# Attention scatter: projection on four 64x64 tiles, subs of 32, 32 and 64 pairs, majors loaded once

### What is the reference?

```python
a = jnp.einsum('bsh,kh->bsk', all_memory, Ur)       # (2048, 50, 64), float32
l = jnp.einsum('bh,kh->bk', last_memory, Wr)
h = jnp.tanh(a + l[:, None, :])
scores = jnp.einsum('bsh,h->bs', h, Vr_w) + Vr_b
probs = jax.nn.softmax(scores, axis=-1)
out = jnp.zeros((B, 5000)).at[jnp.arange(B)[:, None], seq_item].add(probs)
```

### What does the change do?

The projection runs on four 64x64 tiles of TensorE: the two row halves of the input are the two rows of a pair, and the two column halves are steps 0 to 24 and 25 to 49. Each group writes two banks, and one tanh reads both. Subs hold 32, 32 and 64 pairs in nine groups. ScalarE copies the last memory out of PSUM as bfloat16, TensorE subtracts the copy there with a negative identity, twice, and ScalarE copies the three parts. All units of the scatter (twelve) run in row halves, first the three parts of row 0, then those of row 1, and the majors are loaded once for the three. VectorE builds majors for 16 pairs at a time and minors for 32. Items are loaded first, the lead on ScalarE's queue.

```diff
-SUB = 32
-GROUP_S = (13, 13, 12, 12)
+SUB = (32, 32, 64)
+GROUP_S = ((7, 6, 12), (13, 12), (7, 6, 6, 6))
-MAJOR_CHUNK, MINOR_CHUNK = 8, 16
+MAJOR_CHUNK, MINOR_CHUNK = 16, 32
-SIZES = (11, 11, 10) * (SUBS - 1) + (6, 6, 6, 6, 4, 4)
+SIZES = (11, 11, 10, 11, 11, 10, 12, 12, 12, 12, 10, 6)
-OUT_BANKS = 4
+OUT_PAIR = (2, 2, 2, 1, 2, 0, 1, 2, 0, 1, 2, 0)
...
+            def l_matmuls(late):
...
+                for n, b in enumerate(range(BLOCKS)[l_blocks(late)]):
+                    for r in range(2):
+                        ins = pe.matmul(l_ps[HALF * r:HALF * (r + 1), HID * b:HID * (b + 1)], from_blocks[:, r, n, :], w_t,
+                                        start=b == 0, stop=False, skip_group_check=True)
+            def l_less(late, step):
...
+                pe.matmul(l_ps[:, cols], negative[:, step, :], (l_whole, l_second)[step][:, cols], start=False,
+                          stop=step == 1, skip_group_check=True).then_inc(l_full, 1)
...
-                pe.matmul(to, u_t, x[:, u, cols], start=True, stop=False)
+                for half in range(2):
+                    at = X_AT[n] + cols * half
+                    for r in range(2):
+                        row = slice(HALF * r, HALF * (r + 1))
+                        pe.matmul(pair_ps[n % 2][HALF * half:HALF * (half + 1), r, 0:cols], u_t[row, :],
+                                  x[row, at:at + cols], start=True, stop=False, skip_group_check=True)
+            def add_l(n):
...
+                for b in range(SUB[u] // BLOCK):
+                    for r in range(2):
+                        row = slice(HALF * r, HALF * r + PARTS * BLOCK)
+                        to = pair_ps[n % 2][:, r, 0:GROUP_COLS[n]].rearrange("p (s g) -> p s g", g=SUB[u])
+                        ins = pe.matmul(to[:, :, BLOCK * b:BLOCK * (b + 1)],
+                                        l_parts[row, SUB_AT[u] // BLOCK + b, :, :].rearrange("p a k -> p (a k)"),
+                                        eye[row, :].unsqueeze(1).to_broadcast((PARTS * BLOCK, steps, BLOCK)),
+                                        start=False, stop=True, skip_group_check=True)
...
+            def again(to, loaded, moving, stop, row):
+                return pe.add_instruction(mybir.InstMatmult(
+                    name=nc.get_next_instruction_name(), engine=mybir.EngineType.PE,
+                    ins=[pe.lower_ap(moving), pe.lower_ap(loaded, for_matmul_weights=True)], outs=[pe.lower_ap(to)],
+                    start_tensor_calc=False, stop_tensor_calc=stop, ldweights=False, tile_size=(HALF, P),
+                    tile_position=(row, 0)))
...
+                    cols = slice(MINORS * (g - g0), MINORS * (g - g0 + 1))
+                    for r in range(2):
+                        for c in range(PARTS):
+                            tokens = slice(HALF * r, HALF * r + SEQ)
+                            to, hots = pair_ps[pair][:, r, cols], major_hot[tokens, g, :]
+                            if c == 0:
+                                pe.matmul(to, hots, weighted[tokens, g, 0, :], start=True, stop=False)
+                            else:
+                                ins = again(to, hots, weighted[tokens, g, c, :], c == PARTS - 1, HALF * r)
...
 (VectorE's order; before, majors of 8 and minors of 16 pairs, l_others ahead of them)
-            l_others(0, 1)
             item_codes()
-            l_others(1, SUBS)
+            majors(0)
+            majors(1)
+            minors(0)
+            majors(2)
+            majors(3)
+            minors(1)
             maxima(0)
+            majors(4)
             normalise(0)
+            majors(5)
             other_parts(0)
             weigh(0)
+            maxima(1)
             weigh(1)
             weigh(2)
             normalise(1)
+            majors(6)
             other_parts(1)
             weigh(3)
             weigh(4)
             weigh(5)
+            minors(2)
             maxima(2)
+            majors(7)
+            minors(3)
             normalise(2)
             other_parts(2)
+            for i in range(6, UNITS):
+                weigh(i)
```

More of the change, by code:

```diff
@@ L58 @@
 ITEM_STEPS = 5
-IDENT_AT, IOTA_AT, WIDE_AT, PAD_AT = 1, 2, 4, 5
-LEAD_COLS = 3 * P
-BIAS_AT = LAYERS * 32
+NEG_AT, IDENT_AT, IOTA_AT, LAST4_AT, PAD_AT = 5, 6, 7, 8, 9
+FIRST_AT = HID
+LATE_AT = FIRST_AT + 2 * FIRST_BLOCKS * HALF
+LEAD_COLS = LATE_AT + 2 * LATE_BLOCKS * BLOCK
+V_AT = HID
+BIAS_AT = V_AT + LAYERS * 32
 REST_COLS = BIAS_AT + 1
-WARM = 4
-A_BANKS = 2
+WARM = 5
 def sub_of(i):
-    return EDGES[i] // SUB
-def fill_of(i):
-    return 2 * i if i < SPLIT_UNITS else SPLIT_UNITS + i
+    return max(u for u in range(SUBS) if SUB_AT[u] <= EDGES[i])
 def majors_for(i):
@@ L84, in minors_for, with step_of @@
     return -(-EDGES[i + 1] // MINOR_CHUNK)
[L87 to L93, removed]
+def step_of(token):
+    j, m = divmod(token, VALID)
+    b, at = divmod(m, PICKED)
+    t, half = divmod(at, 2)
+    return STEPS * half + SCORE_S * (2 * t + b) + j
 def build(nc, x_drams, item_dram, lead_dram, rest_dram, out_dram):
@@ L99, in sb @@
             return ctx.enter_context(nc.sbuf_tensor(name, shape, dt))
-        def bank(name):
-            return ctx.enter_context(nc.psum_tensor(name, [P, 512], F32))
         def sem(name):
             return ctx.enter_context(nc.semaphore(name))
-        lead = sb("lead", [P, LEAD_COLS])
-        w_t, last, u_t = lead[:, 0:P], lead[:, P:2 * P], lead[:, 2 * P:3 * P]
+        lead = sb("lead", [HID, LEAD_COLS])
+        w_t = lead[:, 0:HID]
+        last_first = lead[:, FIRST_AT:LATE_AT].rearrange("h (r b m) -> h r b m", r=2, m=HALF)
+        last_late = lead[:, LATE_AT:].rearrange("h (q g) -> h q g", g=BLOCK)
+        last4 = sb("last4", [HID, 2, LATE_BLOCKS, HALF])
         rest = sb("rest", [P, REST_COLS])
-        bias = rest[:, BIAS_AT:REST_COLS]
-        zeros = sb("zeros", [P, SUB])
+        u_t, bias = rest[:, 0:HID], rest[:, BIAS_AT:REST_COLS]
+        zeros = sb("zeros", [P, HALF])
         ident = sb("ident", [P, P])
[L114 to L119, removed]
+        eye = sb("eye", [P, BLOCK], BF16)
+        negative = sb("negative", [P, 2, P], BF16)
+        x = sb("x", [P, X_AT[-1]])
+        l_whole = sb("l_whole", [P, BLOCKS * HID], BF16)
+        l_second = sb("l_second", [P, BLOCKS * HID], BF16)
+        l_parts = sb("l_parts", [P, BLOCKS, 2, HID], BF16)
+        h = [sb(f"h{u}", [P, 2, STEPS * SUB[u]]) for u in range(SUBS)]
         iota = sb("iota", [P, P], BF16)
-        iota_wide = sb("iota_wide", [P, WIDTH], BF16)
         item = sb("item", [P, PAIRS], I32)
@@ L140, in build @@
         major_hot = sb("major_hot", [P, PAIRS, P], BF16)
[L141 to L144, removed]
+        minor_hot = sb("minor_hot", [P, PAIRS, MINORS], BF16)
+        weighted = sb("weighted", [P, PAIRS, PARTS, MINORS], BF16)
         out_sb = sb("out_sb", [P, PAIRS * WIDTH])
[L147 to L155, removed]
+        pair_ps = [ctx.enter_context(nc.psum_tensor(f"pair_ps{b}", [P, 2, 512], F32)) for b in range(BANK_PAIRS)]
+        s_ps = ctx.enter_context(nc.psum_tensor("s_ps", [P, 512], F32))
+        misc_ps = ctx.enter_context(nc.psum_tensor("misc_ps", [P, 512], F32))
+        l_ps, warm_ps = pair_ps[2][:, 0, :], pair_ps[2][:, 1, :]
+        t_ps = misc_ps[0:MOST, 0:SCORE_S * STRIPS * PICKED].rearrange("g (j q) -> g j q", j=SCORE_S)
+        p_ps = misc_ps[:, 256:256 + MOST]
         item_loaded = sem("item_loaded")
@@ L159, in build @@
         rest_loaded = sem("rest_loaded")
-        x_loaded = [sem(f"x_loaded{i}") for i in range(len(X_PIECES))]
+        x_loaded = [sem(f"x_loaded{n}") for n in range(len(GROUPS))]
         zeros_ready = sem("zeros_ready")
@@ L227, in _ @@
         def _(pool):
+            pool.memset(negative[:, :, :], 0.0).then_inc(pool_step, 1)
+            pool.wait_ge(pool_step, 1)
             pool.wait_ge(zeros_ready, 1)
-            pool.affine_select(out=ident[:, :].rearrange("p (a b) -> p a b", b=SUB),
-                               in_=zeros[:, :].unsqueeze(1).to_broadcast((P, P // SUB, SUB)),
-                               compare_op=ALU.not_equal, fill=1.0, base=0, pattern=[[-SUB, P // SUB], [-1, SUB]],
+            for d in range(2):
+                for r in range(2):
+                    at, n = HALF * r + BLOCK * (1 + d), BLOCK * (COPIES - 1 - d)
+                    pool.affine_select(out=negative[:, d, at:at + n], in_=zeros[:, 0:n], compare_op=ALU.not_equal,
+                                       fill=-1.0, base=-at, pattern=[[-1, n]], channel_multiplier=1)\
+                        .then_inc(pool_step, 1)
+            pool.wait_ge(pool_step, NEG_AT)
+            pool.affine_select(out=ident[:, :].rearrange("p (a b) -> p a b", b=32),
+                               in_=zeros[:, 0:32].unsqueeze(1).to_broadcast((P, P // 32, 32)),
+                               compare_op=ALU.not_equal, fill=1.0, base=0, pattern=[[-32, P // 32], [-1, 32]],
```

(152 more changed lines are left out.)

343 lines of the change are left out of this document (142 added, 201 removed).

### Where does the old version spend its time?

How to read it: one execution, slowest core, us unless ns; L and a number is a source line. 1 busy time by engine, 2 the same in 40 slices (tenths; PEclk the granted TensorE clock), 3 DMA queues, 4 the chain that set the end, 5 groups by cost and what they waited for, 6 DMA issues and landing times.

```text
span 51.4 us, 2002 instructions; the slowest of 8 cores (49.4 to 51.4 us)
## 1 busy us (share of the span) xinstructions
PE 42.3 (82%) x866; PEld 28.6 (56%) x866; DVE 35.2 (69%) x79; ACT 25.7 (50%) x66; POOL 1.3 (3%) x9
## 2 busy tenths in 40 slices
PE   2925899999999998999999999999795479997000
PEld 2701578345436345858664749459494369996000
DVE  0301870899803869978999996899958999946200
ACT  0726004244635746388976477957569344554000
POOL 2700000000000000000000000000000000000000
PEclk9999999999999999999999999999999995579955
DMA  0399789998950000008084404454172780856293
GB/s 0 86 275 199 135 289 306 337 285 294 318 235 38 0 0 13 0 0 348 16 346 158 186 0 167 184 178 176 54 294 82 302 331 35 316 212 236 105 336 114
DMA packets 3897, 8.96 MB, mean 175 GB/s; under 512 B 560, under 2 KB 1840, under 8 KB 3888
## 3 DMA queue, kind: packets, MB, share of 16 engines
q1 hardware_dynamic: 3600, 8.72, 50.1%
q10 hardware_dynamic: 288, 0.12, 0.9%
HBM read 3.59 MB, written 5.24 MB: 172 GB/s over the span
## 4 chain that ended last, share of the span: by engine, by line
PE 70%; DMA 8%; ACT 5%; issue 4%; DVE 4%; SPq 1%
PE a_ps L516 27%; PE out_ps L586 15%; PE out_ps L590 10%; DMA x<-x_dram 8%; PE a_ps L527 6%; PE s_ps L542 5%; PE misc_ps L558 3%; ACT out_sb L285 3%; PE s_ps L520 2%; DVE weighted L422 2%; PE misc_ps L566 1%; ACT sc L272 1%; DVE out_sb L501 1%; SPq L214 1%; DVE parts L407 0%
## 5 line engine op out<-in xcount | busy, mean ns | idle before, releaser
L516 PE MATMUL a_ps<-x,lead 128*128 128x416 f32 (+1 forms) x32 | 16.6, 604 | 0.8 <-DMA x<-x_dram 0.8
L285 ACT ACTIVATE out_sb<-out_ps 128x440 f32<-128x440 f32 (+3 forms) x22 | 10.6, 527 | 7.1 <-PE out_ps L586 4.7
L255 ACT ACTIVATE h<-a_ps 128x416 f32<-128x416 f32 (+1 forms) x16 | 8.1, 504 | 5.8 <-PE a_ps L527 5.4
L362 DVE TENSOR_TENSOR major_hot<-iota,major 128x1024 bf16<-128x1024 bf16 x16 | 10.5, 678 | 0.0
L586 PE MATMUL out_ps<-weighted,major_hot 50*128 50x40 bf16 x576 | 9.2, 177 | 1.3 <-issue 1.0
L586 PEld LDWEIGHTS out_ps<-weighted,major_hot 50*128 50x128 bf16 x576 | 8.0, 93 | 3.0 <-issue 2.7
L516 PEld LDWEIGHTS a_ps<-x,lead 128*128 128x128 f32 x32 | 5.9, 215 | 3.7 <-issue 1.4
L422 DVE TENSOR_TENSOR weighted<-minor_hot,parts 128x1320 bf16<-128x1320 bf16 (+1 forms) x9 | 7.0, 821 | 0.1
L527 PE MATMUL a_ps<-eye,l_parts 128*128 128x416 bf16 (+1 forms) x16 | 5.8, 359 | 0.0
L590 PE MATMUL out_ps<-weighted_wide,major_hot 114*128 114x80 bf16 x96 | 5.2, 237 | 0.3 <-issue 0.3
L590 PEld LDWEIGHTS out_ps<-weighted_wide,major_hot 114*128 114x128 bf16 x96 | 5.1, 124 | 0.4 <-issue 0.4
(11 more groups left out here) (40 smaller groups left out, 25.5 us busy)
## 6 DMA issues: line engine op xcount, KB each, us to landing
out<-out_sb SPq DMA_DIRECT2D x6, 440.0 KB, 2.6
x<-x_dram SPq DMA_DIRECT2D x4, 384.0 KB, 9.8
x<-x_dram SPq DMA_DIRECT2D x3, 416.0 KB, 9.9
out<-out_sb SPq DMA_DIRECT2D x3, 400.0 KB, 2.6
out<-out_sb SPq DMA_DIRECT2D x4, 240.0 KB, 2.5
x<-x_dram SPq DMA_DIRECT2D x2, 208.0 KB, 4.7
out<-out_sb SPq DMA_DIRECT2D x2, 160.0 KB, 2.1
lead<-lead_dram SPq DMA_DIRECT2D x1, 192.0 KB, 3.2
```

The lines of the kernel that those rows point to most:

```text
L255: act.activation(h[:, u % 2, cols], a_ps[n % A_BANKS][:, 0:cols.stop - cols.start], ACT.Tanh)\
L285: act.activation(out_sb[:, cols], out_bank(fill_of(i) + r, cols.stop - cols.start), ACT.Copy)\
L362: return dve.tensor_tensor(to.rearrange("k g (m a) -> k g m a", a=2), numbers, codes[:, at:at + chunk, :].unsqueeze(2).to_broadcast(shape) ...
L516: pe.matmul(to, u_t, x[:, u, cols], start=True, stop=False)
```

### How fast was the old version?

| what | before |
|---|---|
| time, median of 3 runs | 53.81 us (53.39 to 54.04) |
| span of the profiled execution, slowest core | 51.4 us |
| spans of the 8 cores | 49.4 to 51.4 us |
| busy: PE, DVE, ACT | 42.3, 35.2, 25.7 us |
| share of the chain that ended last: PE a_ps L516 and L527 | 27% and 6% |
| the same: PE out_ps L586 and L590 | 15% and 10% |
| HBM read, written | 3.59 MB, 5.24 MB |

### What was expected?

With TensorE's work cut, VectorE was to bound the kernel until the last weighing near 32.7 us, then stores until 40; two for waits gave a span of 42, plus 2.4 made 44.4 us, range 42.3 to 47.8.

### What happened to the run time?

New time over old: 1.024, so slower.

| | before | after |
|---|---|---|
| time, median of 4 runs | 53.72 us (53.39 to 54.04) | 54.58 us (54.34 to 54.87) |
| profiled execution: its own time, span | -, 51.4 us | 54.66, 52.9 us |
| first weighing starts | 19.4 us | 24.5 us |
| last eviction ends | 47.8 us | 47.3 us |
| from there to the end of the span | 3.6 us | 5.6 us |

The first weighing is VectorE's first multiplication of minors with the parts of the softmax; the last eviction is the last copy out of PSUM. The change made the kernel 2.4% slower: ratio 1.024, 95% interval 1.014 to 1.033. That it is slower is clear; whether by more than 2% is not. The forecast was 44.4 us.

A forecast was written before the change was run, and what follows sets the result against it.

The forecast's parts named there:

- The projection on four tiles takes about half the time: Projection on TensorE (L516): four 64x64 tiles side by side stream 3,200 columns each instead of 6,400; about half of 16.6 us goes.
- VectorE sets the first weighing, at 16 us: Front: VectorE starts majors at about 5 us; majors 7.8, minors 1.9, small operations 1.5; first weighing about 16 instead of 19.4.
- The forecast's 27.7 us of VectorE's work: VectorE's majors, minors, small operations and weighing (9.3 us), from about 5 us until the last weighing ends near 32.7 us.
- The scatter of the last 32 pairs falls from 5.2 to 3.1 us: Scatter's end on TensorE: the last 32 pairs at the rate of row halves, 9.2 us per 96 pairs, 3.1 instead of 5.2.
- The stores set the end: End: 2.62 MB in six units, free from about 31 us, stored at some 335 GB/s in 7.8 us, about 1 to land: 40 us.
- The way named for the other side: Projection: fp32 tiles sharing no time stream 4 x 3,200 columns, L516 grows by 16.6 us, time about 59 us; slower had chance 0.03.

### Why was the prediction wrong?

The main cause of the outcome: on the slowest core TensorE runs at half pace until about 20 us, which delays the first softmax, and idle time of TensorE in front holds it there. With ten matmuls on zeros added in front the changed kernel took 50.9 instead of 54.6 us, which is less than the 53.7 of the kernel before. That explains why the kernel got slower and not faster; it does not explain the whole distance to the forecast of 44.4 us, as 50.9 is still 6.5 us above it.

By stretches of the slowest core, forecast and measured: the first weighing at 16 and 24.5 us, from there to the end of the last weighing 16.7 and 18.2 us, from there to the end of the span 9.3 and 10.2 us. Of the 10.9 us between the spans 8.5 lie in front of the first weighing. The filled gaps take back 3.7 of them; the other 4.8 are the chain of work through all engines ahead of the first weighing, which the forecast never added up.

- **The projection on four tiles takes about half the time.** Its mechanism was right; the sum of 8.3 us holds only at full pace. The trace of before did not show it in the way that was said: durations of score matmuls that add up to more than their busy time show overlap, and the scatter's on two tiles do so too (576 of 177 ns in 9.2 us). The changed kernel shows it: eight matmuls of 384 columns take 0.81 us to the next instruction's start, where two on the whole array took 0.65, so that eight in a row would take 2.6. The 0.81 us replace two groups of before, 1.30 us. The projection's total fell from 16.6 to 10.5 us, because the third to fifth groups took 1.6 to 1.7 us each; with the gaps filled in both kernels it fell from 15.3 to 8.0.
- **TensorE's pace in the forecast's sum.** It was left out. The profile of before already showed matmuls of one shape at different durations in front (1.38 and 0.81 us), yet the sum took no account of what the new order does to them. In the changed kernel TensorE idles from 4.5 to 6.5 us (the projection's weights now come with the second load of ScalarE's queue), from 8.9 to 9.4 and from 15.6 to 16.5 us (it waits for ScalarE's copies of the last memory, which VectorE used to split). The full pace comes at 20 us instead of 11.5, and on the eight cores between 15 and 21 us instead of 8 and 11.5. The granted clock's column reads 1.00 in both stretches; only the durations tell: 1.56 and 0.88 us for eight matmuls of one shape. By the Trainium skill, page "TensorE: Matmul & The Clock Gate", "What's actually happening", "the default state is throttled, and activity releases the throttle". The run with the filled gaps agrees: more work in front, and all eight cores were at full pace by 9 us. Two of the eight cores reached it near 15 us with the same idle stretches, and their first weighing started 2 us earlier; what sets a core's moment within these bounds, and which stretch counts, stays open. Later in the kernel the column does show a fall: after TensorE had worked 0.09 us of the microsecond from 35 and 0.27 of the next, it fell to 0.50.
- **VectorE sets the first weighing, at 16 us.** This is the step that failed. VectorE began its majors at 5.07 us, as forecast, and had done all that stood before the maxima by 11.2. Then it was idle for 9.8 us, waiting for the chain of projection, tanh, scores and transposes, and weighed first at 24.5 us. The forecast's 27.7 us of VectorE's work were, if anything, too many: from 5 us to the end of the last weighing it was busy 24.8. A sum of one engine's work is a time only if nothing upstream is later, and the upstream chain was never added up. Even with the gaps filled VectorE waits 5.8 us and the first weighing comes at 20.8 us, against 18.0 in the kernel before with filled gaps. Of these 2.8 us the traces put 2.0 ahead of the first projection, which starts at 7.15 instead of 5.13 us: its weights come with ScalarE's second load, and on the slowest core the added matmuls run up to it. Another 0.6 lie between that projection and the first scores. No run isolates either.
- **Moving VectorE's work.** With all its majors and minors taken ahead of the first maxima, the kernel took 53.4 to 54.3 us, 0.3 to 1.2 less, and not the 50.5 us that were expected if VectorE's order were the limit.
- **The scatter of the last 32 pairs falls from 5.2 to 3.1 us.** It took 0.100 us a pair, or 3.2 us, but that is luck. The 5.2 us of before were measured at a granted clock of 0.68, the 3.1 worked out from rows at 1.00; the changed kernel runs this part at 0.50, and at 1.00 took 0.077 us a pair.
- **The stores set the end.** Right in kind and about in size, wrong in place. Five units of 400 to 480 KB and one of 240 become free within 6 us, and the last store landed 5.0 us after its issue. From the first free unit to the end of the span the forecast allowed 11 us (31 to 42), and it took 11.3 (41.6 to 52.9). Without the stores of four of these units the kernel took 52.5 instead of 54.6 us, so the stores add 2 us to a chain that is already 10 us late.
- **The middle.** From the first weighing to the last eviction the kernel took 22.8 instead of 28.4 us; the front took back 5.1 of these 5.6 us and the end 2.0. Not all of the 5.6 is gain: part is work moved ahead. Before the first weighing TensorE had begun 76% of the projection's columns, where it had begun 57% before the change. No run separates the two.
- **The way named for the other side**, tiles that share no time, did not happen. The kernel got slower for a reason that the forecast did not name, and the chance of 0.06 for anything but faster by over 2% was far too small.

### What carries over to other kernels?

Add up the first pass through every engine, from the first load to the first output, before taking the busiest engine's total for a time: here that engine waited 9.8 us for another. When a change shortens TensorE's work or puts its operands behind other loads and engines, look for idle time in the first microseconds and compare equal shapes early and late in the timeline, on more than one core; a few matmuls on zeros there brought 3.6 of 54.6 us. Look at when the output becomes free: half of the 5.24 MB became free within 6 us at the end, and the stores of three quarters of that half cost 2 us. Whether smaller units would shorten it was not tested.

### What did the runs show of the hardware?

The granted clock in the records can read 1.00 while TensorE works at half pace: 1.56 and 0.88 us for one shape, both at 1.00. Later in the same run the record does fall to 0.50. Cores that run the same instructions in one execution changed pace 5 us apart, near 15 and near 20 us, and those that changed later ended 1.2 to 2.8 us later.

Four 64x64 tiles with 384 float32 columns take 0.81 us from start to next start at full pace, where a full 128x128 matmul of 384 columns took 0.65 (0.88 against 0.81 us from first start to last end); the Trainium skill, page "TensorEngine Tiling (Array Packing)", "Key Properties", says that different tiles can load weights and multiply in parallel, and the trace agrees, with a quarter of the time on top. With the majors loaded once for three matmuls, and one row's three ahead of the other's, the scatter took 11 x 0.077 = 0.85 us for 11 pairs instead of 0.94, a tenth less, both at a granted clock of 1.00.
